# Where VectorE computes row statistics inside the slots of a kernel-attention stage

## The chip, the cores and the metric

The kernel runs on one core of one Trainium2 chip. The metric is the device time of one execution in microseconds (us). The five engines of the core work side by side, each through its own queue of instructions in order, and meet only at semaphores: TensorE (PE in the profile), VectorE (DVE), ScalarE (ACT), GpSimd (POOL) and SyncE (SP), which here issues DMAs.

## The reference

16 samples of 49 image patches and 77 text words form 126 rows of 192 numbers each. The image rows come from a patch product with a layer norm, the text rows from an embedding table with a layer norm. Then follow four blocks, each added to its input: a kernel attention with a GELU network, a routed network of 8 experts, a causal attention, and an attention with a mixture of 4 experts. The change lies in the first block, and in the norms ahead of it:

```python
h = concatenate([_L0_tok_ref(...), _L0_txt_ref(...)], axis=1)
h = h + _L0_attn_ref(_layernorm(h, axis=-1), ...)

# inside _L0_attn_ref, 12 heads of 16, 64 features:
h = _layernorm(x, ln1_g, ln1_b)
u = einsum('bhnd,md->bhnm', xn, proj)
diag = 0.5 * sum(square(xn), axis=-1, keepdims=True)
stab = max(u, axis=-1)          # queries; keys: max over (-2, -1)
features = ratio * (exp(u - diag - stab) + EPS)
ctx = einsum('bhnm,bhnd->bhmd', k_p, qkv)
attn = einsum('bhnm,bhmd,bhn->bhnd', q_p, ctx, d_inv)
x = x + attn
h2 = gelu(_layernorm(x, ln2_g, ln2_b) @ W1 + b1) @ W2 + b2
return x + h2
```

So each row passes through a norm of its own (raw), a second one of the whole block (emb), and a third inside the attention, which the kernel derives from the second; after the attention comes the norm ahead of GELU (mid).

## The kernel before

One sample is one tile of 126 rows by 192 columns. Samples go in four groups of G = 4 (NG = 4). The stage in question is a software pipeline of slots: every engine has a `kernel_slot(s)`, VectorE for s = -4 to 17, and each slot works on several samples at once, from sample s + 4, whose tokens are prepared, down to sample s - 1, whose residual is added. The order of the work is written out by hand: an engine's queue is the order of the calls, and `between(s, i)` puts the rest into four places (i = 0 to 3) of a slot.

VectorE's slot s is: `key_max(s + 2)` (L606, L607), which makes the diagonal kdiag; `key_shift(s + 2)` (L584), which waits for TensorE's product of that diagonal with ones (L1420); place 0; `floored_outputs(s)` (L614); place 1; `query_max(s + 3)` (L598, L601); `squares(s + 4)` (L590), which waits for sq from GpSimd (semaphore f_sq); place 2; `kernel_attended(s)` (L621, L624); `count_mid(s - 1)` (L629); place 3. With k = (s + 8) // 4 and r = s % 4, the places carry, for the group k = 1, 2, 3 that comes next: `image_rows` (L546), `embedded_sums(k)`, which is `row_moments` of the raw rows (four bn_stats at L515, seven small instructions at L522 to L528), `raw_scales` (L555), `embedded_affine` (L561, L562), `embedded_moments(k)`, which is the same eleven instructions on the finished embeddings, `emb_scales` (L570 to L573) and `second_scales` (L578, L579). `text_sums` (L535, L537) comes in slots -3 and -1 at place 1. `mid_moments(g)` is seven small instructions for the GELU norm of group g.

GpSimd's slot s (L360 on) is in this order: in r = 1 `raw_power`, in r = 3 `emb_power`, in r = 2 `mid_power`, each an inverse square root of 126x4 numbers at L316 that waits for VectorE's moments; `kernel_residual(s - 1)` (L336, L338); in r = 3 `second_power`, which waits for `emb_scales`; and `kernel_tokens(s + 4)` (L348, L354, L359), whose last operation writes sq.

TensorE's slot s is: key features of s + 1 (L1381), transposed maxima of s + 2 (L1406), context of s (L1414), place 0, L1420 (waits for kdiag), query features (L1425, waits for ScalarE's exponential L1113), place 1, transposes (L1370), outputs (L1441), place 2, transposes (L1370), features of s + 3 (L1381), place 3, back transposes (L1457). Its places carry image products (L1302, L1305) in slots -3 to -1 and 1 to 3, and image transposes in slots 0 and 4.

ScalarE's slot begins with `second_norm(s + 4)` (L1094), which waits for `second_scales` of its group, then come the exponential L1113 with L1115, copies, the exponential L1123 and copies; in r = 1 it ends with `raw_norms` (L1082), which waits for `raw_scales`.

Of the kernel before, what the change touches and what calls it, by code (L numbers as in the profile page):

```python
# [41 lines left out]
G = 4  # L42
# [17 lines left out]
def program(nc, p1, tokw, tok_b, ids, types, word_emb, type_emb, rows_in, text_in, eps_in, vecs, favor_in, f_w1, f_b1, f_w2,  # L60
            enc_w, sw_w, x_w1, x_b1, x_w2, x_b2, a_w, g_w, gate_w, gate_bias, m_w1, m_b1, m_w2, m_b2, gamma,
            rope, ident_in, centre_in, same_in, causal_in, expand_in, iota_in, out):
    with ExitStack() as ctx:
# [141 lines left out]
        def S(name):  # L205
            if name not in sems:
                sems[name] = sem(name)
            return sems[name]
# [48 lines left out]
        def inside(k):  # L257

            return not isinstance(k, int) or 0 <= k < B

        @block.gpsimd
        def _(pool):
# [57 lines left out]
            def raw_power(k):  # L320
                power(raw, raw["var"], raw["rstd"], k, k % NG, "raw")

            def emb_power(k):
                power(emb, emb["back"], emb["rstd"], 2 * k, k, "emb")

            def second_power(k):
                power(emb, back2, rstd2, 2 * k + 1, k, "emb")

            def mid_power(k):
                power(mid, mid["var"], mid["rstd"], k, k, "mid")  # L330

            def kernel_residual(k):

                pool.wait_ge(S("f_at"), k + 1)
                pool.wait_ge(S("f_x1"), k + 1)
                nc.gpsimd.tensor_tensor(x1[:, k, :], x1[:, k, :], at[:, 0, :], ALU.add).then_inc(S("f_x1sum"), 1)  # L336
                pool.wait_ge(S("f_x1sum"), k + 1)
                nc.gpsimd.tensor_tensor(stream[:, k, :], stream[:, k, :], x1[:, k, :], ALU.add).then_inc(S("f_x2sum"), 1)  # L338
# [5 lines left out]
            def kernel_tokens(k):  # L344

                x = fx[:, k % 2, :]
                pool.wait_ge(S("f_xs"), k + 1)
                nc.gpsimd.tensor_tensor(x, x, vec[:, V_L1G, :], ALU.mult).then_inc(S("pool_step"), 1)  # L348
                steps[0] += 1
                pool.wait_ge(S("pool_step"), steps[0])  # L350
                if inside(k - XP):
                    pool.wait_ge(S("f_ctx"), k - XP + 1)
                padded = xpad[:, k % XP, :, 0:HD]
                nc.gpsimd.tensor_tensor(padded, x.rearrange("p (h d) -> p h d", d=HD),  # L354
                                        vec[:, V_L1B, :].rearrange("p (h d) -> p h d", d=HD), ALU.add).then_inc(S("f_xp"), 1)
                pool.wait_ge(S("f_xp"), k + 1)
                if inside(k - 2):
                    pool.wait_ge(S("f_ss"), k - 1)
                nc.gpsimd.tensor_tensor(sq[:, k % 2, :].rearrange("p (h d) -> p h d", d=HD), padded, padded, ALU.mult).then_inc(S("f_sq"), 1)  # L359

            def kernel_slot(s):
                if s % G == 1 and 0 < (s + 7) // G < NG:
                    raw_power((s + 7) // G)
                if s % G == 3 and 0 < (s + 5) // G < NG:
                    emb_power((s + 5) // G)
                if s % G == 2 and inside(s - 6):
                    mid_power((s - 6) // G)
                if inside(s - 1):
                    kernel_residual(s - 1)
                if s % G == 3 and 0 < (s + 5) // G < NG:  # L370
                    second_power((s + 5) // G)
                if inside(s + 4):
                    kernel_tokens(s + 4)
# [45 lines left out]
        def _(dve):  # L419
# [92 lines left out]
            def row_moments(x, source, k, eps, dst):  # L512

                for b in range(G * k, G * k + G):
                    ins = nc.vector.bn_stats(x["st"][:, b, :], source[:, b, :])  # L515
                done(ins)
                return finished_moments(x, k, eps, dst)

            def finished_moments(x, k, eps, dst):

                rows, mean_, var_, msum_, mdif_ = (group(x[part], k % NG) for part in ("st", "mean", "var", "msum", "mdif"))
                nc.vector.tensor_tensor(msum_, rows[:, :, 1], rows[:, :, 4], ALU.add)  # L522
                nc.vector.tensor_tensor(mdif_, rows[:, :, 1], rows[:, :, 4], ALU.subtract)
                done(nc.vector.tensor_tensor(var_, rows[:, :, 2], rows[:, :, 5], ALU.add))
                nc.vector.tensor_scalar(mean_, msum_, 0.5, None, ALU.mult)
                done(nc.vector.scalar_tensor_tensor(mdif_, mdif_, 0.25, mdif_, ALU.mult, ALU.mult))
                done(nc.vector.scalar_tensor_tensor(var_, var_, 1.0 / D, mdif_, ALU.mult, ALU.add))
                return nc.vector.tensor_scalar(group(dst, k % NG), var_, eps, None, ALU.add)  # L528
# [12 lines left out]
            def image_rows(k, p):  # L541

                dve.wait_ge(S("tok_back"), 2 * k + p + 1)
                b = G * k + 2 * p
                back = bank[0:TI, 4 if k > 1 else 3 + 4 * p, 0:2 * D].rearrange("p (b d) -> p b d", b=2)
                nc.vector.tensor_copy(stream[0:TI, b:b + 2, :], back).then_inc(S("tok_in"), 1)  # L546

            def embedded_sums(k):

                dve.wait_ge(S("tok_in"), 2 * k + 2)  # L550
                row_moments(raw, stream, k, epsrow[:, 0:1], raw["var"]).then_inc(S("raw_var"), 1)

            def raw_scales(k):
                dve.wait_ge(S("raw_rstd"), k + 1)
                nc.vector.scalar_tensor_tensor(group(raw["back"], k), group(raw["mean"], k), -1.0, group(raw["rstd"], k),  # L555
                                               ALU.mult, ALU.mult).then_inc(S("raw_ready"), 1)

            def embedded_affine(k):

                dve.wait_ge(S("raw_norm"), G * k + G)  # L560
                done(nc.vector.tensor_tensor(group(stream, k), group(stream, k), rowtab[:, 1, :].unsqueeze(1).to_broadcast([T, G, D]), ALU.mult))  # L561
                done(nc.vector.tensor_tensor(group(stream, k), group(stream, k), rowtab[:, 2, :].unsqueeze(1).to_broadcast([T, G, D]), ALU.add))  # L562

            def embedded_moments(k):
                row_moments(emb, stream, k, 1e-5, emb["back"]).then_inc(S("emb_var"), 1)

            def emb_scales(k):

                dve.wait_ge(S("emb_rstd"), 2 * k + 1)
                done(nc.vector.tensor_tensor(group(back2, k), group(emb["var"], k), group(emb["rstd"], k), ALU.mult))  # L570
                done(nc.vector.tensor_tensor(group(back2, k), group(back2, k), group(emb["rstd"], k), ALU.mult))
                nc.vector.tensor_scalar(group(back2, k), group(back2, k), 1e-5, None, ALU.add).then_inc(S("emb_var"), 1)
                nc.vector.scalar_tensor_tensor(group(emb["back"], k), group(emb["mean"], k), -1.0, group(emb["rstd"], k), ALU.mult, ALU.mult)  # L573

            def second_scales(k):

                dve.wait_ge(S("emb_rstd"), 2 * k + 2)
                done(nc.vector.tensor_tensor(group(scale2, k), group(emb["rstd"], k), group(rstd2, k), ALU.mult))  # L578
                nc.vector.scalar_tensor_tensor(group(back2, k), group(emb["mean"], k), -1.0, group(scale2, k), ALU.mult, ALU.mult).then_inc(S("emb_ready"), 1)  # L579
# [53 lines left out]
            def mid_moments(g):  # L633
                finished_moments(mid, g, 1e-5, mid["var"]).then_inc(S("mid_var"), 1)
# [41 lines left out]
            def between(s, i):  # L676

                k, r = (s + 8) // G, s % G
                if 0 < k < NG:
                    if r == 0 and i == 0:  # L680
                        image_rows(k, 0)
                    if r == 0 and i == 3:
                        image_rows(k, 1)
                        embedded_sums(k)
                    if r == 1 and i == 2:
                        raw_scales(k)
                    if r == 2 and i == 0:
                        embedded_affine(k)
                    if r == 2 and i == 3:
                        embedded_moments(k)  # L690
                    if r == 3 and i == 0:
                        emb_scales(k)
                    if r == 3 and i == 3:
                        second_scales(k)
                if s in (-3, -1) and i == 1:
                    text_sums((s + 7) // 2)
                if r == 1 and i == 0 and inside(s - 5):
                    mid_moments((s - 5) // G)
                if s >= B - 8 and i == 0:
                    gelu_front(s - B + 8)  # L700
# [1278 lines left out]
```

## Time and profile before

| | |
|---|---|
| runs of the kernel, median of 3 (lowest, highest) | 966.33 us (966.21, 972.42) |
| profiled execution, its own time | 969.88 us |
| its span in the trace | 968.1 us |
| mean granted clock of TensorE, share of full speed | 0.963 |
| busy: TensorE, weight loads, VectorE, ScalarE, GpSimd | 93%, 69%, 46%, 36%, 22% |

The span is the time from the first to the last recorded instruction, and the execution's own time holds what lies around it too. A busy share is the sum of an engine's instructions over the span; matmuls are pipelined, so 93% does not mean that TensorE is at its peak. In the trace an instruction has a start, a duration and, where its engine was idle before it, the length of that idle time and the instruction that ended it. PEclk is the clock granted to TensorE: 1.00 is 2.4 GHz, 0.50 is 1.2 GHz.

### The profile page before, as it was taken

The page shows a single profiled execution, that of the slowest core. Times are in us where ns is not written, and L with a number is a line of the kernel's source. Part 1 is how long each engine was busy: PE and PEld are TensorE (multiplying, and loading weights), DVE is VectorE, ACT ScalarE, POOL GpSimd, SP SyncE. Part 2 cuts the span into 40 slices and gives each one's busy share as a digit, 9 for nine tenths or more (in the row PEclk, how much of TensorE's full clock was granted, in tenths as well). Part 3 has the DMA queues.
Part 4 walks back from the last instruction along what each step waited for, and adds up shares of the span by engine and source line. Part 5 has one row for each costly group of instructions (what it writes and reads, how often), then busy time and mean ns, then how long its engine had stood idle before and what let it go on. Part 6 is the DMA issues. An engine that isn't in the chain of part 4 may idle for free.

```text
span 968.1 us, 18106 instructions
## 1 busy us (share of the span) xinstructions
PE 904.6 (93%) x7536; PEld 670.7 (69%) x7536; DVE 448.8 (46%) x1392; ACT 346.7 (36%) x636; POOL 216.1 (22%) x231
## 2 busy tenths in 40 slices
PE   5989988979999979899998999998899999999995
PEld 4868866856665644688876778776567768677674
DVE  3674566653353441656663555665321520531413
ACT  0235555643232221455543454444213122222311
POOL 7243334352002010243323434332000000000000
PEclk9989979999999976999999999998999999999998
DMA  9660000000000000000000000000000000000000
GB/s 284 176 215 35 2 1 1 2 1 1 1 1 1 1 0 1 2 1 2 2 2 1 2 2 1 2 2 2 1 1 1 17 1 1 17 1 1 17 1 16
DMA packets 8572, 19.76 MB, mean 20 GB/s; under 512 B 3040, under 2 KB 5983, under 8 KB 8236
## 3 DMA queue, kind: packets, MB, share of 16 engines
q1 hardware_dynamic: 6272, 16.77, 5.3%
q0 software_dynamic: 1088, 1.09, 0.5%
q8 instruction: 60, 0.98, 0.4%
q10 hardware_dynamic: 1132, 0.76, 0.3%
q14 instruction: 20, 0.16, 0.1%
HBM read 17.20 MB, written 1.55 MB: 19 GB/s over the span
## 4 chain that ended last, share of the span: by engine, by line
PE 85%; DVE 8%; ACT 3%; issue 2%; DMA 1%; POOL 1%; SPq 0%; DVEq 0%; ACTq 0%
PE bank L1543 13%; PE bank L1535 13%; PE bank L1732 6%; PE bank L1577 4%; PE bank L1302 4%; PE bank L1484 3%; PE bank L1496 3%; PE bank L1669 3%; PE bank L1592 3%; PE bank L1707 3%; PE bank L1657 2%; PE bank L1381 2%; PE bank L1727 2%; PE bank L1683 2%; PE bank L1714 2%
## 5 line engine op out<-in xcount | busy, mean ns | idle before, releaser
L1543 PEld LDWEIGHTS bank<-w_m,work 128*126 128x126 f32 x768 | 124.2, 188 | 9.7 <-issue 9.7
L1543 PE MATMUL bank<-w_m,work 128*126 128x192 f32 x768 | 129.3, 328 | 0.0
L1535 PE MATMUL bank<-xt,w_m 64*128 64x504 f32 x576 | 128.8, 595 | 0.4 <-DVE x L893 0.4
L1267 ACT ACTIVATE work<-bank,w_mb 128x504 f32<-128x504 f32 x96 | 60.1, 677 | 192.6 <-PE bank L1535 192.6
L1535 PEld LDWEIGHTS bank<-xt,w_m 64*128 64x128 f32 x576 | 54.7, 189 | 61.4 <-issue 60.7
L998 DVE SCALAR_TENSOR_TENSOR work<-bank,pe_,work 126x192 f32<-126x192 f32 x48 | 17.8, 413 | 140.2 <-PE bank L1543 140.2
L309 POOL TENSOR_TENSOR zstd<-zvar,halves 126x12 f32<-126x12 f32 x16 | 36.6, 2290 | 96.6 <-DVE zvar L938 96.6
L303 POOL TENSOR_SCALAR_AFFINE_SELECT work<-work 126x1512 f32<-126x1512 f32 x16 | 24.5, 1529 | 122.3 <-ACT work L1216 122.3
L1216 ACT ACTIVATE work<-bank 126x1512 f32<-126x1512 f32 x32 | 45.8, 1430 | 12.1 <-PE bank L1669 12.1
L1302 PE MATMUL bank<-p_sb,work 128*128 128x196 f32 x192 | 38.1, 350 | 10.4 <-DVE work L495 10.4
L413 POOL TENSOR_TENSOR rstd<-var,halves 126x4 f32<-126x4 f32 x3 | 3.0, 1007 | 198.8 <-DVE var L451 198.8
L1206 ACT COPY work<-bank 128x378 f32<-128x378 f32 x32 | 15.2, 474 | 85.9 <-PE bank L1683 85.9
L1302 PEld LDWEIGHTS bank<-p_sb,work 128*128 128x128 f32 x192 | 33.2, 199 | 12.0 <-issue 10.8
L1732 PE MATMUL bank<-w_a,xt 96*126 96x192 f32 (+1 forms) x128 | 38.7, 426 | 2.3 <-ACT xt L1235 2.3
L886 DVE RECIPROCAL rden<-bank 126x12 f32<-126x12 f32 x32 | 7.5, 233 | 71.0 <-PE bank L1714 71.0
L1577 PE MATMUL bank<-seam,w_x 96*128 96x504 f32 x64 | 37.7, 719 | 2.1 <-issue 2.1
L1484 PE MATMUL bank<-xt,w_f 64*128 64x504 f32 x144 | 33.7, 599 | 4.8 <-ACT work L1106 3.4
L1732 PE MATMUL bank<-w_g,seam 97*126 97x192 f32 (+1 forms) x128 | 37.4, 414 | 0.0
L880 DVE TENSOR_REDUCE smax<-bank 126x6 f32<-126x756 f32 x32 | 30.2, 943 | 11.2 <-PE bank L1657 11.1
L1707 PE MATMUL bank<-work,vpad 126*32 126x126 f32 x768 | 27.3, 274 | 6.0 <-DVE x L893 4.0
L1496 PE MATMUL bank<-w_f,work 128*126 128x192 f32 x192 | 32.7, 328 | 0.0
L1496 PEld LDWEIGHTS bank<-w_f,work 128*126 128x126 f32 x192 | 31.0, 188 | 0.8 <-issue 0.7
(280 smaller groups left out, 1737.4 us busy)
## 6 DMA issues: line engine op xcount, KB each, us to landing
w_m<-m_w SPq DMA_DIRECT2D x2, 2304.0 KB, 20.8
work<-tokw SPq DMA_DIRECT2D x3, 960.0 KB, 10.7
p_sb<-p SPq DMA_DIRECT2D x3, 768.0 KB, 18.3
w_f<-f_w SPq DMA_DIRECT2D x2, 576.0 KB
out<-stream SPq DMA_DIRECT2D x3, 378.0 KB
vec<-vecs SPq DMA_DIRECT2D x1, 850.5 KB
p_sb<-p SPq DMA_DIRECT2D x3, 256.0 KB, 12.6
w_x<-x_w SPq DMA_DIRECT2D x2, 384.0 KB
```

What stands on the lines that cost most here:

```text
L309: nc.gpsimd.tensor_tensor(zstd[:], zvar[:], halves[:, 1, 0:HEADS], ALU.pow).then_inc(S("g_std"), 1)
L880: nc.vector.tensor_reduce(top.rearrange("p (c j) -> p j c", j=QB)[:, js, :], scores, AX.X, ALU.max).then_inc(S(n + "_m"), 1)
L1216: nc.scalar.activation(prt[:, k % 2], bank[0:T, 0:QB, 0:SB], ACT.Exp, scale=HD ** -0.5 if n == "a" else 1.0).then_inc(S(n + "_p"), 1)
L1267: nc.scalar.activation(hid[:, f, :], bank[:, 2 + 4 * (pair % 2) + f % 2, 0:GT], ACT.Relu, bias=w_mb1[:, e, f:f + 1]).then_inc(S("n_hid"), 1)
L1302: return mm(bank[:, 5 if k == 1 else 4, 0:G * TI], w[:, 0:TA], grid[:, :, dy:dy + 7, dx:dx + 7], start=first, stop=last, skip_group_check= ...
L1484: ins = mm(bank[:, 2 + h, 0:GT], w_f1[halves_of(h), c, p, :], xt3[halves_of(h), c, :], start=(c == 0), stop=(c == NH - 1))
L1496: ins = mm(bank[0:T, 4 + pair, i * D:(i + 1) * D], hid[:, f, t * T:(t + 1) * T], w_f2[:, f, :], start=(f == 0), stop=(f == FC - 1))
L1535: ins = mm(bank[:, 2 + 4 * (pair % 2) + h, 0:GT], w[rows, c, p, :], xt3[rows, c, :], start=(c == 0), stop=(c == NH - 1))
L1543: ins = mm(bank[0:T, 4 + t // 2, t % 2 * D:(t % 2 + 1) * D], hid[:, f, t * T:(t + 1) * T], w[:, f, :], start=(f == 0), stop=(f == FC - 1))
L1577: ins = mm(bank[:, hidden_bank(k, c), 0:GT], w_x1[:, h, c * 128:(c + 1) * 128], xtg[0:KC, h, :], start=(h == 0), stop=(h == NK - 1))
L1707: ins = mm(bank[PAD * j:PAD * j + PAD, 6, cols], vpad[:, (k + (n == "g")) % VB, QB * c + j, :], prt[:, k % 2, j, cols], start=True, stop=True)
L1732: ins = mm(out_, tokens[0:rows, c, :], w[0:rows, c, col:col + width], start=(c == 0), stop=(c == NK - 1))
```

## The change

On VectorE `embedded_sums(k)` moves from the end of a slot r = 0 to place 0 of the next slot, `embedded_moments(k)` from the end of a slot r = 2 to place 0 of the next slot, so both now stand behind `key_max` and `key_shift` of that slot. `emb_scales(k)` moves from place 0 to place 1 of its slot r = 3. `mid_moments(0)` moves from place 0 of slot 5 to place 1 of slot 6, and on GpSimd `mid_power(0)` from slot 6 to slot 7; the other groups' moments keep their slots (9, 13, 17 and powers in 10, 14, 18).

```diff
--- before.py
+++ after.py
@@ -363,7 +363,9 @@
                     raw_power((s + 7) // G)
                 if s % G == 3 and 0 < (s + 5) // G < NG:
                     emb_power((s + 5) // G)
-                if s % G == 2 and inside(s - 6):
+                if s == G + 3:
+                    mid_power(0)
+                if s > G + 3 and s % G == 2 and inside(s - 6):
                     mid_power((s - 6) // G)
                 if inside(s - 1):
                     kernel_residual(s - 1)
@@ -681,20 +683,23 @@
                         image_rows(k, 0)
                     if r == 0 and i == 3:
                         image_rows(k, 1)
+                    if r == 1 and i == 0:
                         embedded_sums(k)
                     if r == 1 and i == 2:
                         raw_scales(k)
                     if r == 2 and i == 0:
                         embedded_affine(k)
-                    if r == 2 and i == 3:
+                    if r == 3 and i == 0:
                         embedded_moments(k)
-                    if r == 3 and i == 0:
+                    if r == 3 and i == 1:
                         emb_scales(k)
                     if r == 3 and i == 3:
                         second_scales(k)
                 if s in (-3, -1) and i == 1:
                     text_sums((s + 7) // 2)
-                if r == 1 and i == 0 and inside(s - 5):
+                if s == G + 2 and i == 1:
+                    mid_moments(0)
+                if s > G + 2 and r == 1 and i == 0:
                     mid_moments((s - 5) // G)
                 if s >= B - 8 and i == 0:
                     gelu_front(s - B + 8)
```

## Rows read from the trace of the kernel before

**Rows 1.** The page's part 4: engines' shares of the chain that ended last
```profile
PE 85%; DVE 8%; ACT 3%; issue 2%; DMA 1%; POOL 1%; SPq 0%; DVEq 0%; ACTq 0%
```

**Rows 2.** The chain of waits, 20 to 260 us; columns: start us, us, what
```profile
61.64 1.05 DVE embst L515 x4
```

**Rows 3.** Timeline of TensorE, line 1420; last bracket: idle before it, releaser
```profile
64.19 0.59 PE L1420 MATMUL bank<-kdiag,ones 12*126 12x12 f32 x2 [2.12 <-DVE kdiag L607]
...
83.89 0.38 PE L1420 MATMUL bank<-kdiag,ones 12*126 12x12 f32 x2 [0.21 <-DVE kdiag L607]
...
106.81 0.38 PE L1420 MATMUL bank<-kdiag,ones 12*126 12x12 f32 x2 [0.41 <-DVE kdiag L607]
...
126.21 0.59 PE L1420 MATMUL bank<-kdiag,ones 12*126 12x12 f32 x2 [1.98 <-DVE kdiag L607]
...
147.60 0.38 PE L1420 MATMUL bank<-kdiag,ones 12*126 12x12 f32 x2 [2.05 <-DVE kdiag L607]
```

**Rows 4.** Busy time by stretches: length, PE, PEld, DVE, ACT, POOL, PEclk, DMA
```profile
64.10:70.80 6.70, 6.62 (x46) 5.26 (x48) 3.28 (x11) 2.20 (x4) 4.21 (x5) 0.50 1.03 372
...
139.20:142.50 3.30, 3.30 (x27) 2.60 (x23) 0.88 (x3) 2.19 (x5) 0.36 (x1) 0.50 0.00 0
...
149.40:152.80 3.40, 3.40 (x27) 2.75 (x25) 0.88 (x4) 1.58 (x4) 2.67 (x4) 0.50 0.00 0
...
156.20:159.60 3.40, 2.66 (x29) 1.98 (x29) 2.15 (x6) 3.33 (x7) 1.85 (x4) 1.00 0.00 0
```

**Rows 5.** Timeline of VectorE, slots 2 and 3
```profile
104.18 1.12 DVE L515 BATCH_NORM_STATS2 embst<-stream 126x6 f32<-126x192 f32 x4
...
106.16 0.17 DVE L528 TENSOR_SCALAR embback<-embvar 126x4 f32<-126x4 f32 x1
...
107.23 0.18 DVE L584 SCALAR_TENSOR_TENSOR xpad<-ssum,bank 126x12 f32<-126x12 f32 x1 [0.47 <-PE bank L1420]
...
113.37 0.34 DVE L590 TENSOR_REDUCE ssum<-sq 126x12 f32<-126x192 f32 x1
...
114.90 0.16 DVE L579 SCALAR_TENSOR_TENSOR back<-embmean,scale 126x4 f32<-126x4 f32 x1
```

**Rows 6.** Timeline of GpSimd, slots 3, 5 and 10
```profile
106.41 1.02 POOL L316 TENSOR_TENSOR embrstd<-embback,halves 126x4 f32<-126x4 f32 x1 [10.04 <-DVE embback L528]
...
110.97 0.50 POOL L359 TENSOR_TENSOR sq<-xpad 126x192 f32<-126x192 f32 x1
...
129.34 0.51 POOL L359 TENSOR_TENSOR sq<-xpad 126x192 f32<-126x192 f32 x1
...
172.29 1.19 POOL L354 TENSOR_TENSOR xpad<-seam,vec 126x192 f32<-126x192 f32 x1
```

**Rows 7.** Timeline of VectorE, slots -1, 5 and 9
```profile
65.44 0.95 DVE L535 TENSOR_TENSOR stream<-stream,rowtab 126x768 f32<-126x768 f32 x1
...
66.42 1.74 DVE L537 SCALAR_TENSOR_TENSOR stream<-typerows,typef,stream 126x192 f32<-126x192 f32 x4
...
71.27 1.02 DVE L598 TENSOR_REDUCE mq<-bank 126x6 f32<-126x384 f32 x2 [3.10 <-PE bank L1381]
...
125.49 0.23 DVE L528 TENSOR_SCALAR rawvar<-rawvar,epsrow 126x4 f32<-126x4 f32 x1
...
134.22 0.15 DVE L555 SCALAR_TENSOR_TENSOR rawback<-rawmean,rawrstd 126x4 f32<-126x4 f32 x1
...
164.77 0.18 DVE L584 SCALAR_TENSOR_TENSOR xpad<-ssum,bank 126x12 f32<-126x12 f32 x1 [0.47 <-PE bank L1420]
...
169.52 0.34 DVE L590 TENSOR_REDUCE ssum<-sq 126x12 f32<-126x192 f32 x1
```

**Rows 8.** Timeline of ScalarE and TensorE, slots 4, 6 and 8
```profile
115.10 0.55 ACT L1094 ACTIVATE seam<-stream,back,scale 126x192 f32<-126x192 f32 x1 [1.40 <-DVE back L579]
...
137.45 0.94 PE L1425 MATMUL bank<-xsh,w_f 64*128 64x126 f32 x12 [1.41 <-ACT fbuf L1113]
...
155.95 0.55 ACT L1094 ACTIVATE seam<-stream,back,scale 126x192 f32<-126x192 f32 x1 [3.46 <-DVE back L579]
```

## The prediction

> **What bounds the kernel now.** I read the page first: TensorE's work makes up 85% of the chain that ended last, VectorE 8% of it [rows 1]. Then I asked that chain for the stretch where the diff acts, the attention stage with kernel features, 43 to 205 us. There the chain leaves TensorE for VectorE's four bn_stats five times, in slots -2, 0, 2, 4 and 6; the first of the five is shown [rows 2]. The timeline of TensorE says what each costs: the small product of the diagonal (L1420) starts late, waiting for the diagonal kdiag of L607, which stands on VectorE behind the statistics. The five waits are 2.12, 0.21, 0.41, 1.98 and 2.05 us, 6.8 us together [rows 3]. Those of slots 1 and 3 are short because image products fill TensorE there. So the part that the change can remove is 6.8 us, 0.7% of the span, and whatever the waits drag behind them: in the stretch after the first wait the granted clock is 0.50, the lower level of 1.2 GHz, for nearly seven microseconds, and again for some 3.4 us each in slots 6 and 7 [rows 4].
>
> **The change part by part.** No instruction is added or dropped, no DMA is moved, and SP's queue is not touched. On VectorE eleven instructions (four bn_stats, seven small ones) move, for two groups k = 2, 3 (embedded_sums) and for three groups k = 1, 2, 3 (embedded_moments), from the end of a slot to behind the key shift of the next one. For k = 1 embedded_sums meets no instruction on the way (no maximum exists in slot -3), so that move is nothing. emb_scales goes behind floored_outputs, and the seven instructions of mid_moments(0) go from slot 5 to slot 6; on GpSimd mid_power(0) goes to slot 7, behind emb_power.
>
> The direct gain is the wait at L1420. But the statistics do not only hold the maximum: GpSimd's power waits for them, and in GpSimd's queue the power stands ahead of kernel_residual, second_power and kernel_tokens(s+4), whose last product (L359, sq) VectorE needs for squares(s+4) in the same slot, L590. Today the power starts before the slot's maximum. After the change it starts after the key shift plus the statistics, and everything behind it on GpSimd is late by that. This new wait is the main term to work out. Its pieces: key shift 0.42 behind L1420 (106.81 to 107.23), bn_stats 0.08 behind that, 1.98 from the first bn_stats to the last small instruction L528 (104.18 to 106.16) [rows 3, 5]; from L528 to the end of sq 5.31 with two powers (106.16 to 111.47), or 4.36 with one (125.49 to 129.85) [rows 5 to 7]. Without a new wait L590 comes 4.75 behind the key shift, as in slot 9, which has no statistics (164.77 to 169.52) [rows 7].
>
> Slots -1 to 0 (embedded_moments(1)). L1420 goes from 64.19 to about 62.1, the key shift to 62.5, L528 ends at 64.8, the power (1.02) at 65.9, four small scales (0.17 each, as L528) at 66.6, the text sums (65.44 to 68.16, 2.72) at 69.3. So the query maximum, at 71.27 before, comes at 69.3: 2.0 earlier [rows 6, 7]. Until then TensorE, now at full clock, would run out of work for some 2.7 us (my estimate, from the same order of instructions at full speed), more than the 2.12 us after which its clock was low before. I charge one low stretch like the one at 149.4 us [rows 4]. Its price: L1420 takes 0.59 low and 0.38 full [rows 3], so 3.4 us lose 1.2 by that ratio and 1.7 if all time halves; I take 1.4. Term: -2.0 + 1.4 = -0.6, bounds -2.0 (clock stays) and +0.9 (two stretches).
>
> Slot 1 (embedded_sums(2)). The wait of 0.21 goes; sq ends at 84.1 + 0.5 + 2.0 + 4.4 = 90.5 or so (key shift near 84.1), and L590 stays behind image products. In slot 3, also with image products, it came 6.1 behind the key shift [rows 5]; the same here gives 90.2. Term: -0.2, bounds -0.2 and +0.3.
>
> Slots 3 to 4 (embedded_moments(2)). L1420 106.40, key shift 106.82, L528 108.88, sq ends 114.2. emb_scales, now behind floored_outputs, adds 0.1 to 0.7. L590 came at 113.37, so it is late although L1420 is 0.41 earlier. From L590 to second_scales (L579) are 1.53, from there to ScalarE's second norm 0.20 [rows 5, 8]: it goes from 115.10 to 116.05 up to 116.6. That norm is the head of slot 4's chain, so all of it is lost: +0.95 to +1.5. I take +1.1, nearer to the uncontended scales; with a low clock in slot 4 it would be +2.9 at most.
>
> Slots 5 to 6 (embedded_sums(3), mid_moments(0)). L1420 goes from 126.21 to 124.23, key shift 124.65, L528 126.73, sq ends 131.1. Undisturbed L590 would come at 129.4, so 1.7 of the 2.0 gained is lost again in the new wait. But the low clock before fell together with this wait (its L1420 takes 0.59), and without it slot 5 runs full: raw_scales (L555), about 0.3 behind L590, comes at 131.4 where it stood at 134.22, and TensorE's L1425, which waits for ScalarE's norms behind it, at 134.6 where it stood at 137.45 [rows 3, 7, 8]: -2.8. In slot 6 TensorE waits twice (for the diagonal, for ScalarE), at least as long as before, so I keep a low stretch there and add up to 0.8 for its coming earlier; mid_moments(0), seven instructions in about 1.1, stands ahead of query_max where VectorE idles, 0.2 late at most. I take +0.6 for both. Term: -2.2, bounds -3.7 (no low stretch) and -1.6.
>
> Slots 7 to 8 (embedded_moments(3), mid_power(0)). Without its wait L1420 stands at 147.60 - 2.05 = 145.55, key shift 145.97, L528 148.03, sq ends at 153.34, and mid_power(0), a power of 1.02 now ahead of kernel_residual, makes that 154.35. L579 follows at 155.9, the second norm at 156.1; before it was at 155.95 [rows 3 to 6, 8]. So nothing is gained, +0.15, and TensorE would now idle late in slot 7, for about 4 us by my estimate, not 2.05 early in it; slot 8, at full clock before [rows 4], would start low: +1.4. Term: +1.5, bounds 0 and +2.2.
>
> Sum: -0.6 - 0.2 + 1.1 - 2.2 + 1.5 = -0.4 us. After slot 9 the order is as before and the rest shifts as a block. The profiled execution took 969.88 (span 968.10, 1.78 around it), 3.55 above the median of the runs, 966.33; it would become 969.5. On the runs' scale that is 965.9: no change that can be measured.
>
> **The rivals.** (1) The clock stays up in the new waits. For it: slot 8 holds full clock though TensorE is busy for only 2.66 of 3.40 us. Against: each of the three waits of about 2 us came with a low stretch, at 64.1, in slot 5 and at 149.4 [rows 3, 4]. It gives back 1.4 each in slots 0 and 8 and 0.6 in slot 6, 3.4 in all: -0.4 - 3.4 = -3.8, 962.5. The Trainium skill ("TensorE: Matmul & The Clock Gate", section "What's actually happening") says that the gate follows recent activity and that the moment of a switch differs between runs; the low stretches of one trace agree with the first, and no single trace can show the second. By it, this rival and my case could both occur in one set of runs.
>
> (2) Slower: GpSimd's chain runs at its long durations. Once it decides in slots 3, 5 and 7, each delay of it counts. kernel_tokens' second operation took 0.59 mostly but 1.19 in slot 10, when VectorE ran a 126x768 product [rows 6]; two such delays, 1.2 per slot in three slots, make +3.6, so 966.33 - 0.4 + 3.6 = 969.5. It decides from the point where sq ends more than the gained wait plus VectorE's slack behind L584, 4.75, after the key shift. Against: before, in slots 3, 5 and 7, these operations had the short durations. The Trainium skill ("GPSIMD Engine Reference", section "1. Specifications") says that GpSimd shares its SBUF interfaces with VectorE and is slowed by instructions of two SBUF inputs; the 1.19 agrees. By it the moved small sums, 4 columns wide, would slow little, so the rule speaks for the short durations here.
>
> (3) The new wait does not bite, and all five waits and the low stretches behind three of them go: -6.8 - 5 x 1.4 = -13.8, 952.5. For it: GpSimd is busy 22% only. Against: the queue order above; kernel_tokens(s+4) cannot pass the power. Only if L590 came 7.4 behind the key shift anyway would it hold.
>
> **How the numbers follow.** My case 0.47, rival 1 0.27, rival 2 0.20, rival 3 0.06. One per cent, 9.7 us, is about what a measurement of this kernel tells from no change; only rival 3 passes it. So faster 0.06, slower 0.01 and same 0.93. The lower bounds of the terms add to -5.0 (clock kept everywhere), the upper ones to about +4.7; with half a microsecond more for the scatter of the runs the range is 961 to 971.
>
> **What would show it.** Right: L1420 waits for kdiag no more than 0.5 in slots -1 and 1, but VectorE's idle time before L590 ends on GpSimd's sq, 1 to 2 us in slots 3 and 5 and over 3 us in slot 7; second norms of slots 4 and 8 at 0 to 1.5 us later within their slots; slot 5 at full clock, slots 0 and 8 in part at the low one. Wrong: no wait on sq before L590; a time under 957; or TensorE's five waits still there.

## The result and the profile after

The changed kernel takes 975.42 us (median of 20 runs, 973.50 to 986.07), the kernel before, on the same chip, 968.06 us (20 runs, 966.21 to 978.87). The ratio is 1.0082, 95% interval 1.0055 to 1.0110: slower by some 7.9 us, where 0.4 us less was forecast. Ratios here leave out runs more than 1.5% above the fastest of their kernel, so they are not always those of the medians. The profiled execution after takes 974.13 us with a span of 972.4 us and a mean granted clock of 0.961 (before: 969.88, 968.1, 0.963). In the changed file lines of VectorE stand 2 lower (L590 is now L592) and those of ScalarE and TensorE 5 lower (L1420 is L1425); GpSimd's keep their numbers.

The first answer is the page's part 4, the engines' shares of the chain that ended last:

```profile
PE 82%; DVE 6%; issue 5%; POOL 3%; ACT 2%; DMA 1%; SPq 0%; POOLq 0%; DVEq 0%; ACTq 0%
```

Against [rows 1], VectorE gave back 2 points and GpSimd took 2. The chain of waits says where. Of the five bn_stats that stood in it one is left, that of slot -1 ([rows 2], now at 61.98 us), with GpSimd's power behind it. Asked for slot 5, the chain has GpSimd's queue there from the power to the product sq, with VectorE right behind it, and it is the same in slots 3 and 7:

```profile
129.18 1.02 POOL rawrstd L316
130.20 0.57 POOL x L336
130.84 0.59 POOL stream L338
131.43 0.55 POOL seam L348
132.06 0.59 POOL xpad L354
132.72 0.52 POOL sq L359
```

The timeline of VectorE in slots 3, 5 and 7 has the new wait, that of squares(s + 4) for sq. The rows that answer in [rows 5, 7] have no bracket, so VectorE was not idle there:

```profile
115.59 0.35 DVE L592 TENSOR_REDUCE ssum<-sq 126x12 f32<-126x192 f32 x1 [1.25 <-POOL sq L359]
...
133.26 0.35 DVE L592 TENSOR_REDUCE ssum<-sq 126x12 f32<-126x192 f32 x1 [1.25 <-POOL sq L359]
...
153.92 0.35 DVE L592 TENSOR_REDUCE ssum<-sq 126x12 f32<-126x192 f32 x1 [2.79 <-POOL sq L359]
```

The timeline of TensorE shows what that does one slot later. The diagonal's product starts without a wait in slots -1, 1, 3, 5 and 7, but in slots 4, 6 and 8 it now waits, and in slot 0 the transposed maxima wait for the query maximum, which stands on VectorE behind the text sums:

```profile
61.38 0.38 PE L1425 MATMUL bank<-kdiag,ones 12*126 12x12 f32 x2
...
69.56 0.27 PE L1411 MATMUL bank<-ident,mq 126*12 126x126 f32 x1 [2.59 <-DVE mq L600]
...
117.83 0.38 PE L1425 MATMUL bank<-kdiag,ones 12*126 12x12 f32 x2 [0.52 <-DVE kdiag L609]
...
134.97 0.60 PE L1425 MATMUL bank<-kdiag,ones 12*126 12x12 f32 x2 [1.78 <-DVE kdiag L609]
...
156.15 0.60 PE L1425 MATMUL bank<-kdiag,ones 12*126 12x12 f32 x2 [3.86 <-DVE kdiag L609]
```

So 6.8 us of waits [rows 3] became 8.75 us in other places (of these, slot 8 had 0.60 before). The busy times by stretches (columns as in [rows 4]) show the granted clock around the three long ones:

```profile
62.00:69.60 7.60, 4.84 (x67) 3.68 (x64) 6.16 (x23) 3.24 (x7) 4.52 (x5) 1.00 1.02 385
69.70:80.00 10.30, 10.30 (x61) 8.28 (x60) 2.41 (x11) 5.30 (x10) 1.68 (x3) 0.50 0.34 136
...
134.60:141.40 6.80, 5.23 (x32) 3.99 (x32) 3.11 (x8) 4.84 (x10) 3.49 (x5) 0.50 0.00 0
155.10:161.90 6.80, 5.55 (x34) 4.25 (x36) 3.83 (x12) 4.12 (x8) 2.58 (x5) 0.50 0.00 0
```

The reader is to see that the lower level lasts 10.3 us behind slot 0's wait, and that TensorE is busy in all 10.30 of them: the price of the wait is paid after it.

For comparisons between traces I measure the stage from ScalarE's first copy xht (L1127, now L1132) to that of slot 10. A slot is the time from the copy of the slot before to its own.

### The profile page after: what moved, and what is told of

It reads as the page before. It is cut to its first block, busy times and chain, and to the rows that moved or that the text cites. A ratio compares the mean times of both kernels' runs of the same rounds, so it can differ in the third digit from the quotient of the medians.

```text
span 972.4 us, 18106 instructions
## 1 busy us (share of the span) xinstructions
PE 906.9 (93%) x7536; PEld 673.1 (69%) x7536; DVE 447.8 (46%) x1392; ACT 347.0 (36%) x636; POOL 216.1 (22%) x231
## 4 chain that ended last, share of the span: by engine, by line
PE 82%; DVE 6%; issue 5%; POOL 3%; ACT 2%; DMA 1%; SPq 0%; POOLq 0%; DVEq 0%; ACTq 0%
PE bank L1540 13%; PE bank L1548 13%; PE bank L1737 5%; PE bank L1582 4%; PE bank L1307 3%; PE bank L1489 3%; PE bank L1501 3%; PE bank L1674 3%; PE bank L1712 3%; PE bank L1597 3%; PE bank L1732 2%; PE bank L1662 2%; PE bank L1688 2%; PE bank L1719 2%; PE bank L1386 1%
## 5 line engine op out<-in xcount | busy, mean ns | idle before, releaser
L303 POOL TENSOR_SCALAR_AFFINE_SELECT work<-work 126x1512 f32<-126x1512 f32 x16 | 24.5, 1530 | 119.8 <-ACT work L1221 119.8
L415 POOL TENSOR_TENSOR rstd<-var,halves 126x4 f32<-126x4 f32 x3 | 3.0, 1007 | 198.8 <-DVE var L453 198.8
L1307 PEld LDWEIGHTS bank<-p_sb,work 128*128 128x128 f32 x192 | 32.8, 198 | 11.5 <-issue 10.3
L284 POOL TENSOR_TENSOR rstd<-var,halves 126x4 f32<-126x4 f32 x12 | 13.3, 1111 | 84.5 <-DVE var L453 84.5
```

The costliest lines, as they stand in the source:

```text
L1307: return mm(bank[:, 5 if k == 1 else 4, 0:G * TI], w[:, 0:TA], grid[:, :, dy:dy + 7, dx:dx + 7], start=first, stop=last, skip_group_check= ...
```

## The experiments

All ratios are to the kernel before on the same chip. The theory: the moved moments make GpSimd's power late, in its queue it holds kernel_tokens, VectorE waits for sq, and TensorE, one slot later, waits and falls to the low clock, which costs more than the waits. Rivals: the low clock is an accident of an execution; or the moved sums or another part do the harm.

**The changed kernel again.** No edit.

> The changed kernel once more, for a second trace. Theory Q (GpSimd's queue): the idle time of VectorE before the sums of squares ends on GpSimd's sq again, near 1.25, 1.25 and 2.8 us in slots 3, 5 and 7, since these lengths follow from the order of the queues; low clock of TensorE in slots 0, 6 and 8; ratio to the kernel before 1.005 to 1.011. Rival C (chance of the clock): the low stretches lie elsewhere in the stage than in slots 0, 6 and 8, and the loss of the stage against the kernel before is another by more than 3 us.

978.54 us, ratio 1.0079 (1.0039 to 1.0119). The waits for sq sum to 7.4 us (the fourth, of slot -4, is there before too) and stand at the same places. The three long low stretches are there again, and a fourth, of 3.4 us, begins at 119.8 us.

**GpSimd's order.** The tokens ahead of the powers:

```diff
+                if inside(s - 1):
+                    kernel_residual(s - 1)
+                if inside(s + 4):
+                    kernel_tokens(s + 4)
...
                     mid_power((s - 6) // G)
-                if inside(s - 1):
-                    kernel_residual(s - 1)
...
-                if inside(s + 4):
-                    kernel_tokens(s + 4)
```

> The changed kernel with GpSimd's residual and tokens of a slot put ahead of its powers, so that sq no longer stands behind the statistics. Theory Q: no wait for sq in slots 3, 5 and 7; the gains at the diagonal (0.4, 2.0, 2.05 us) stay, the low stretches in slots 6 and 8 go, slot 0 stays as it is: 960 to 967 us, 7 to 14 us below the changed kernel. Rival V (VectorE's own order: the statistics now stand ahead of the floored outputs and the query maximum): the time stays within 2 us of the changed kernel, 973 to 976.

967.22 us, ratio 0.9982 (0.9948 to 1.0017): the loss is gone. VectorE's timeline of this kernel, slots 3, 5 and 7:

```profile
113.66 0.35 DVE L592 TENSOR_REDUCE ssum<-sq 126x12 f32<-126x192 f32 x1
...
129.62 0.34 DVE L592 TENSOR_REDUCE ssum<-sq 126x12 f32<-126x192 f32 x1
...
146.74 0.34 DVE L592 TENSOR_REDUCE ssum<-sq 126x12 f32<-126x192 f32 x1
```

No bracket is left. Slot 0's wait stays (2.24 us in this trace), and slots 0 and 1 are as long as in the changed kernel: 24.2 us. So the order settles slots 3 to 9 and nothing else. The low clock was expected to go there too, but two stretches of 3.4 us remain, at 133.9 and 151.0 us.

**Which of the moves.** Each run puts one move back. The embeddings' moments and scales (emb_back; k1_back is the same for k = 1 alone):

```diff
-                    if r == 3 and i == 0:
+                    if r == 2 and i == 3:
                         embedded_moments(k)
-                    if r == 3 and i == 1:
+                    if r == 3 and i == 0:
                         emb_scales(k)
```

The sums of the raw rows (sums_back):

```diff
                         image_rows(k, 1)
-                    if r == 1 and i == 0:
                         embedded_sums(k)
```

> The changed kernel with the embeddings' moments and scales back at their old places; moved are only the image rows' statistics (slots 1 and 5) and the first GELU moments. Theory Q: the dear new waits (slot 7, 2.8 us, and the text sums behind the power in slots -1 to 0) are gone, one of 1.25 in slot 5 is left against a gain of 2.0 there: within 3 us of the kernel before. Rival V: slot 5 still loses, 3 to 5 us slower than before.

> The changed kernel with the image rows' statistics back at their old place; moved are only the embeddings' moments (slots -1, 3, 7), their scales and the first GELU moments. Theory Q: the losses of slots 0, 4 and 8 are all there, and slot 5 has its old wait of 2.0 us: 4 to 10 us slower than before, at least as slow as the changed kernel less 3. Rival V: as both groups move the same eleven instructions, about 3/5 of the loss, 4 to 5 us.

> The changed kernel with the embeddings' moments and scales of group 1 alone at their old places (slot -1 keeps its old wait of 2.1 us at the diagonal); groups 2 and 3 stay moved. Theory Q: slots 4 and 8 lose as in the changed kernel, slot 0 does not: half of the loss or more stays, 3 to 6 us slower than before. Rival S (slot 0 is the loss: the text sums behind GpSimd's power hold the query maximum, and TensorE's clock falls for three stretches): within 2 us of before.

emb_back 970.35 us, 0.9984 (0.9954 to 1.0015); sums_back 977.36, 1.0084 (1.0053 to 1.0114); k1_back 977.11, 1.0021 (0.9980 to 1.0062, its runs from 964.1 to 982.6). The loss comes with the embeddings' moments and scales, which went together; embedded_sums costs nothing measurable. k1_back shortens slots -1 to 1 to 27.2 us in its trace, but the interval is too wide to price that by time.

**The clock.** In the changed kernel, TensorE gets products of the unit matrix, whose results nobody reads, ahead of the waits of slots 0, 6 and 8; the counterpart does the same in the kernel before at the waits of slots -1, 5 and 7.

```diff
+            def fill(b, n):
+                for _ in range(n):
+                    mm(bank[:, b, 0:112], ident[:], ident[:, 0:112], start=True, stop=True)
...
+                    if s == 0:
+                        fill(7, 12)
                     pe.wait_ge(S("f_mq"), 2 * s + 6)
...
+                    if s in (6, 8):
+                        fill(4, 9 if s == 6 else 20)
                     pe.wait_ge(S("f_kd"), s + 3)
```

and in the kernel before, with the same fill:

```diff
+                    if s in (-1, 5, 7):
+                        fill({-1: 7, 5: 6, 7: 4}[s], 9)
                     pe.wait_ge(S("f_kd"), s + 3)
```

> The changed kernel with products of the unit matrix, whose results nobody reads, on TensorE in front of three waits: 12 before the transposed maximum in slot 0, 9 and 20 before the diagonal's product in slots 6 and 8. Nothing else waits less. Theory K (the price of the waits is the low clock behind them): granted clock 1.00 in slots 0, 6 and 8, and 4 to 9 us below the changed kernel. Theory Q alone (the waits themselves are the price): within 2 us of the changed kernel.

> The kernel before, with nine dummy products of the unit matrix put into TensorE's queue ahead of its wait for the diagonal in slots -1, 5 and 7 (about 2 us each); outputs as before. It is the counterpart of the run in which the changed kernel's three new waits were filled (stage 115.3 us, granted clock full throughout, ratio 1.0017). Theory 'clock': what the change costs is mostly the low clock behind its waits, the waits themselves cost little; then with both kernels at full clock this one's stage is 113 to 116 us, within 2 us of the filled changed kernel, and its time is at most 0.3% below it. Rival 'waits': the new waits themselves put the chain back; then this one's stage is 109 to 112 us, 3 to 6 us below, and its time is 0.4% or more below the filled changed kernel.

filled: 970.94 us, 1.0017 (0.9984 to 1.0051), 0.6% under the ratios of the changed kernel. filled_before: 964.03 us, 0.988 (0.9834 to 0.9926). Busy time by stretches, filled:

```profile
60.00:80.00 20.00, 19.61 (x202) 16.21 (x197) 12.01 (x45) 11.72 (x22) 6.22 (x8) 1.00 0.62 232
115.00:145.00 30.00, 27.63 (x290) 22.69 (x291) 21.50 (x82) 18.03 (x35) 11.28 (x16) 1.00 0.01 1
145.00:165.00 20.00, 19.38 (x201) 16.73 (x202) 13.28 (x47) 12.26 (x23) 10.11 (x18) 1.00 0.01 2
```

and filled_before:

```profile
60.00:80.00 20.00, 19.55 (x201) 16.02 (x199) 14.14 (x57) 11.68 (x22) 7.27 (x10) 1.00 0.71 257
115.00:145.00 30.00, 27.88 (x290) 23.19 (x288) 22.75 (x83) 17.01 (x33) 13.28 (x19) 1.00 0.01 1
145.00:165.00 20.00, 18.20 (x195) 14.79 (x196) 14.91 (x49) 13.80 (x27) 9.99 (x16) 1.00 0.01 2
```

Both hold the full clock (1.00) in all three. The stage takes 115.25 us in the one and 112.58 in the other. That 2.7 us is what the change costs without the clock. The products that nobody reads are some 0.2 us of it: in filled they end 0.10 us later than needed in slot 0; in slot 8 they end 0.57 us late, but the query features behind them start only 0.08 us later than ScalarE's exponential lets them. The 2.7 us lie between the two theories on record (under 2, 3 to 6). The two ratios differ by 1.4%; that fits the letter of the rival (0.4% or more), but it is far more than the stages give. The reason is outside the stage, and stands below.

**A version that beats both.** GpSimd's order of tokens_first, and for group 1 the text sums ahead of the scales (text_first, the diff shows the second edit); then the second edit alone (text_only); then GpSimd's order alone, on the kernel before (tokens_before).

```diff
-                    if r == 3 and i == 1:
+                    if k > 1 and r == 3 and i == 1:
                         emb_scales(k)
...
                     text_sums((s + 7) // 2)
+                    if s == -1:
+                        emb_scales(1)
```

> The kernel with GpSimd's tokens ahead of its powers, and in slot -1 the text sums ahead of the scales of group 1, so that VectorE does not stand still for GpSimd's power there. Theory Q: the query maximum of slot -1 comes 1.1 us earlier, TensorE's idle time before slot 0 falls from 2.2 to about 1.1 us and its clock stays full: 3 to 6 us below the kernel with tokens first, 961 to 966 us. Rival S': the clock falls in slot 0 all the same: at most 1.5 us below it.

> The changed kernel with one edit: in slot -1 the sums of the text rows stand ahead of the four scales of group 1's embeddings instead of behind them; GpSimd's order is that of the changed kernel. Theory 'clock': the query maximum of slot -1 comes some 2 us earlier, TensorE's wait of 2.6 us in slot 0 falls below 1 us, the low clock of 10 us behind it goes too, and slots -1 to 1 shorten from 30.9 to about 25.5 us: stage 117 to 119 us, ratio 1.001 to 1.004. Rival 'order only': just the 2 us go, the clock falls anyway: stage 121 to 122 us, ratio 1.005 to 1.007.

> The kernel before, with GpSimd's kernel_residual and kernel_tokens put ahead of its powers and second_power last. Theory: in the kernel before only one wait of VectorE for GpSimd's product exists (slot -4), so this order by itself gives nothing: ratio 0.998 to 1.002, and what the version with both orders gained (0.9919) comes from the change once its new waits are gone. Rival: GpSimd's order itself is worth 0.4% or more: ratio at most 0.996.

text_first: 962.09 us, 0.9919 (0.9886 to 0.9952), better than both kernels. Its stage takes 108.50 us. text_only: 979.20 us, 1.0040 (1.0004 to 1.0077), stage 118.87. tokens_before: 979.66 us beside 974.89 for the kernel before, 1.0008 (0.9970 to 1.0047): GpSimd's order by itself gives nothing, and it pays only together with the moved statistics. (The text sums' order was not tried on the kernel before.) In its one trace it even costs: the stage takes 126.3 us, and the five waits at the diagonal are 2.33, 0.91, 1.31, 2.57 and 2.95 us, 10.1 where [rows 3] have 6.8. Why they grew is open.

In both runs with the second edit slot 0's wait is 1.02 us, but the clock differs behind it. The timeline of TensorE, text_first:

```profile
67.20 0.27 PE L1413 MATMUL bank<-ident,mq 126*12 126x126 f32 x1 [1.02 <-DVE mq L600]
...
69.41 0.38 PE L1427 MATMUL bank<-kdiag,ones 12*126 12x12 f32 x2
69.72 0.94 PE L1432 MATMUL bank<-xsh,w_f 64*128 64x126 f32 x12
```

and text_only:

```profile
67.76 0.27 PE L1413 MATMUL bank<-ident,mq 126*12 126x126 f32 x1 [1.02 <-DVE mq L600]
...
70.77 0.38 PE L1427 MATMUL bank<-kdiag,ones 12*126 12x12 f32 x2 [0.73 <-DVE kdiag L609]
71.61 0.94 PE L1432 MATMUL bank<-xsh,w_f 64*128 64x126 f32 x12 [0.45 <-ACT fbuf L1120]
```

Busy time by stretches behind it, text_first and then text_only:

```profile
62.00:75.00 13.00, 11.73 (x128) 8.95 (x126) 8.97 (x35) 7.96 (x16) 4.35 (x5) 1.00 0.80 300
```

```profile
72.90:76.10 3.20, 3.19 (x23) 2.35 (x23) 0.88 (x3) 1.92 (x5) 0.00 (x0) 0.50 0.13 51
```

One goes on at 1.00, the other falls to 0.50 five microseconds later, and slots -1 to 1 take 25.2 and 27.8 us. The two are not the same case: text_only waits twice more before it falls, 2.2 us in all, and the timeline of VectorE has the reason, a new wait for sq in slot -1 that text_first does not have:

```profile
69.66 0.35 DVE L592 TENSOR_REDUCE ssum<-sq 126x12 f32<-126x192 f32 x1 [1.73 <-POOL sq L359]
```

GpSimd's second power waits there for the scales, which now stand behind the text sums (its start at 66.79 comes after 1.24 us of idle time that L574 ends), and the tokens stand behind that power: the second edit needs the first. Of text_only's forecast the stage and the ratio held, the 25.5 us for these slots didn't, so it is in part luck that the stage did.

**More traces of both kernels.** No edit.

> The kernel before once more, for a second trace: how far the low stretches of TensorE's clock move from one execution to the next. Theory Q and K: the five waits at the diagonal are the same to 0.2 us; low stretches follow the three long ones again, within 3.5 us. Rival C (chance): at least one of the three has none; the stage to slot 10 is 2 us or more shorter than in the first trace.

> The changed kernel once more, for a third trace. Theory: the three waits for GpSimd's product (about 1.3, 1.3 and 2.8 us) and the wait of 2.6 us in slot 0 stand where they stood in the two traces before, each followed by a low granted clock, and the stage takes 122 to 125 us; time within 0.4% of 976. Rival: the low clock is the accident of an execution: then its place in the stage differs and the stage lies under 120 us.

970.34 and 971.79 us (one run each). The run before2 is what its rival had said, a long wait without a low stretch and a stage 3.9 us shorter; after3's stage, 121.2 us, fell short of the 122 expected, but not under 120. The waits stand where they stood, to 0.02 us: after3 has 1.25, 1.25 and 2.79 us for sq and 2.58 us in slot 0. The low stretches behind them do not keep their length. In after3 slot 0's takes 6.8 us in place of 10.3, and in before2 the one behind slot -1's wait is missing, though that wait is 2.12 us as in [rows 3]. Timeline of TensorE and busy time by stretches, before2:

```profile
63.13 0.38 PE L1420 MATMUL bank<-kdiag,ones 12*126 12x12 f32 x2 [2.12 <-DVE kdiag L607]
```

```profile
64.10:70.80 6.70, 6.53 (x77) 5.11 (x73) 4.98 (x16) 4.35 (x9) 4.33 (x6) 1.00 1.01 359
123.80:127.20 3.40, 3.40 (x24) 2.42 (x25) 2.08 (x7) 1.61 (x4) 3.12 (x5) 0.50 0.00 0
```

The first stretch is that of the first of [rows 4], where the clock was 0.50.

## Why the prediction was wrong

Stage lengths in us, from the traces (two of before, three of after; in brackets their mean):

| slots | forecast | before | after | change of means | both filled, full clock |
|---|---|---|---|---|---|
| -1 to 1 | -0.8 | 29.0, 26.2 (27.6) | 31.0, 30.7, 29.5 (30.4) | +2.8 | 26.2 to 26.7: +0.5 |
| 3, 4 | +1.1 | 19.4, 19.4 | 20.4, 20.4, 20.4 | +1.0 | 19.4 to 20.4: +1.0 |
| 5, 6 | -2.2 | 21.1, 19.9 (20.5) | 18.5, 19.6, 18.5 (18.9) | -1.6 | 18.5 to 18.2: -0.3 |
| 7 to 9 | +1.5 | 26.7, 26.7 | 28.3, 29.6, 28.5 (28.8) | +2.1 | 24.2 to 25.6: +1.4 |
| stage | -0.4 | 120.5, 116.5 (118.5) | 122.6, 124.6, 121.2 (122.8) | +4.3 | 112.6 to 115.3: +2.7 |

**What held.** The mechanism: the three waits for sq came where they were forecast, with 1.25, 1.25 and 2.79 us against 1 to 2, 1 to 2 and over 3 (the last a little short). Slots 3 and 4 came out to 0.1 us. In ScalarE's timeline the norm at the head of slot 4, forecast 0.95 to 1.5 us later, comes 1.0 us later, counted from slot 2's copy, and waits 2.86 us where it waited 1.40 [rows 8]:

```profile
117.33 0.55 ACT L1099 ACTIVATE seam<-stream,back,scale 126x192 f32<-126x192 f32 x1 [2.86 <-DVE back L581]
```

GpSimd's queue in slot 7 was as worked out: two powers ahead of the residual, a third ahead of the tokens, and sq behind them:

```profile
148.01 1.02 POOL L316 TENSOR_TENSOR embrstd<-embback,halves 126x4 f32<-126x4 f32 x1 [9.07 <-DVE embback L530]
149.00 1.01 POOL L316 TENSOR_TENSOR midrstd<-midvar,halves 126x4 f32<-126x4 f32 x1
149.97 0.53 POOL L336 TENSOR_TENSOR x<-x,at 126x192 f32<-126x192 f32 x1
...
151.06 1.02 POOL L316 TENSOR_TENSOR rstd<-back,halves 126x4 f32<-126x4 f32 x1
152.05 0.59 POOL L348 TENSOR_TENSOR seam<-seam,vec 126x192 f32<-126x192 f32 x1
...
153.38 0.51 POOL L359 TENSOR_TENSOR sq<-xpad 126x192 f32<-126x192 f32 x1
```

sq ends at 153.89, 8.2 us behind the key shift at 145.69; forecast were 8.4 (145.97 to 154.35). TensorE's wait in slot 0 was 2.59 us (forecast 2.7), in slot 7 to 8 3.86 (about 4).

**The step that failed** is the price of the clock in slots -1 to 0: "I charge one low stretch like the one at 149.4 us ... I take 1.4", and the gain of 2.0 that it was set against. Two sizes in it were off.

First the new stretch. It took 10.3, 10.2 and 6.8 us in three traces, not 3.4. Slots 0 and 1 took 24.7, 24.4 and 23.1 us, and at full clock, in filled, 20.4: the low clock costs 2.8 to 4.3 us there, not 1.4. The upper bound, two stretches, stopped at 2.9. The price of a low microsecond was right (4.3 of 10.3 is 0.42, 1.4 of 3.4 is 0.41); the length was not.

Then the gain. The query maximum came 6.67 us behind the key shift of slot -1 after (61.81 to 68.48) and 6.46 before (64.81 to 71.27), so 2.0 is right against that trace. But before stood in a low stretch there. In before2, at full clock, the same two are 3.94 us apart (63.55 to 67.49). Timeline of VectorE, before (its maximum is in [rows 7]), before2 and after:

```profile
64.81 0.17 DVE L584 SCALAR_TENSOR_TENSOR xpad<-ssum,bank 126x12 f32<-126x12 f32 x1 [0.68 <-PE bank L1420]
```

```profile
63.55 0.18 DVE L584 SCALAR_TENSOR_TENSOR xpad<-ssum,bank 126x12 f32<-126x12 f32 x1 [0.47 <-PE bank L1420]
...
67.49 1.02 DVE L598 TENSOR_REDUCE mq<-bank 126x6 f32<-126x384 f32 x2 [0.43 <-PE bank L1381]
```

```profile
61.81 0.18 DVE L586 SCALAR_TENSOR_TENSOR xpad<-ssum,bank 126x12 f32<-126x12 f32 x1 [0.47 <-PE bank L1425]
...
68.48 1.02 DVE L600 TENSOR_REDUCE mq<-bank 126x6 f32<-126x384 f32 x2
```

Counted from the copy xht of slot -2 (57.01 in before2, 57.24 after), the key shift came 2.0 us earlier and the maximum 0.8 later. The 2.0 us were not VectorE's; they were the clock's, and an execution of before need not pay them. The table's last column says the same: at full clock these slots lose 0.5 us. This term is 3.6 of the 4.7 us by which the stage was missed.

**Slots 5 to 9** are the smaller misses, 0.6 each, and their sums hide a split that was less good. The table gives it: what a kernel takes above its filled version is the clock's. In slots 5 and 6 the clock costs before 2.0 us (20.5 - 18.5) and after 0.7 (18.9 - 18.2); so 1.3 of the gain is a low stretch of before that went, as the forecast had it, and only 0.3 is order. Before2, with 3.4 us of low clock in slot 5 and not 6.8, had less to lose. In slots 7 to 9 the clock costs 2.5 before and 3.2 after, 0.7 more where 1.4 was priced, and the order loses 1.4 where 0.15 was. Here the norm of 155.95 [rows 8] lay behind the low stretch at 149.4 [rows 4], and a cost of the clock was taken for one of the order, as in slot -1.

**Outside the stage.** The medians differ by 7.4 us, the stages by 4.3. Each run lists its span and its mean granted clock; with two levels, the low time is 2 x (1 - clock) x span. In 204 executions of 11 versions and the three sets of before, each compared with the mean of its own kernel, one us more of low clock goes with 0.39 us more of span. In the runs of the first experiments before had 70.3 us of low clock in the mean and the changed kernel 90.5; in the runs of the result it had 86.2. That is 16 to 20 us more, or 6.2 to 7.9 us of time, where the mean spans lie 7.7 to 8.3 us apart: most of the loss goes with the clock. The traces place 8.5 us more of it in the stage (23.9 against 15.4). At 0.39 the whole of the low time leaves 0.4 to 1.5 us of the loss for the order of the work, where the filled pair gives 2.7: the two ways of dividing the loss do not meet, and the clock's share is known no closer than that.

The rest of the kernel is the same, as the prediction's last step had it ("the rest shifts as a block"), but for the clock, for which it had no term. Low time outside is counted here up to TensorE's last product. Span less stage less 0.39 of the low time outside is 829 to 831.5 us in every trace for which I worked it out (before and after, filled ones and text_first among them), and only the low time outside differs, 44 to 62 us, between executions of one kernel too (before 44.4 and 54.6, after 47.8, 61.4 and 47.8). It also explains the miss on filled_before: 57.4 us of low clock in its runs against 69.9 in filled's on another chip, 4.9 us at 0.39, and 2.7 from the stage make the 7.6 us between their mean spans. Why the changed kernel should have more low clock outside the stage in the mean, by 7 to 12 us (16 to 20 less 8.5), no trace shows; that stays open.

**The rivals.** The first, clock kept in the new waits, is what none of the traces of the changed kernel did. The second, GpSimd's long durations, had the right sign and the wrong cause. They occur in slot 6, which was not among its slots and where VectorE does not wait, and the kernel before has them there too (0.93 at 136.79, 1.18 at 137.79). Timeline of GpSimd, after:

```profile
136.10 0.99 POOL L348 TENSOR_TENSOR seam<-seam,vec 126x192 f32<-126x192 f32 x1 [0.62 <-ACT seam L1099]
137.17 1.19 POOL L354 TENSOR_TENSOR xpad<-seam,vec 126x192 f32<-126x192 f32 x1
```

The third fell with the three waits. Its condition, that the sums of squares do not wait for sq, is what tokens_first and text_first set up, and text_first then got 7.5 us of its 13.8.

## What to carry to other kernels

Moving work behind a critical instruction on one engine is only half a change: follow what it releases in the next engine's queue, and move that too, or the wait comes back there (1.0082 without, 0.9919 with GpSimd's and the text sums' order). Before pricing a stretch, ask the granted clock of the rows it is compared with: a position that was read in a low stretch holds a cost that another execution may not pay. When differences of some 1% count, compare versions also at equal low time, or keep the clock up in both by filling the waits.

## What the runs showed that was not expected

The same wait led to different clocks. Behind the 2.12 us of slot -1, before fell to 0.50 for nearly seven microseconds, before2 not at all, and emb_back and k1_back, with the same 2.12 us there, for 10.2 and 3.4; behind 2.6 us the changed kernel stayed low for 10.3, 10.2 and 6.8 us, with TensorE busy throughout in the first and the last of them. The Trainium skill ("TensorE: Matmul & The Clock Gate", section "What's actually happening") says that the moment of a switch differs between runs of a kernel; the traces agree, and by these numbers the length of the low stretch differs too.

Filling TensorE's idle time with products that nobody reads made the kernel before faster, 0.988 (0.9834 to 0.9926), though kdiag came no sooner for it. Its runs had 57.4 us of low clock against 82.2 in the runs of before beside them, and 24.8 us at 0.39 make 9.7 of the 10.0 us between the mean spans. The traces have 15.4 us of low clock in the stage of before and none in that of filled_before. The other 9 us lie outside it, where nothing was filled, so part of the gain may be luck of these six runs.
